# The last feed-forward weight chunks and the low halves of the second attention's weights move from GpSimd to VectorE

**Profile.** The page is one execution under the profiler, slowest core; times in us unless marked ns, Lnnn a source line. Parts: engine busy times, 40 slices in busy tenths (PEclk is TensorE's granted clock), DMA queues, the critical chain, the costliest instruction groups (busy, mean ns, idle before and its releaser), DMA issues.

```text
span 720.9 us, 16231 instructions
## 1 busy us (share of the span) xinstructions
PE 660.1 (92%) x5782; PEld 527.8 (73%) x5782; DVE 548.9 (76%) x1180; ACT 479.7 (67%) x982; POOL 436.0 (60%) x618
## 2 busy tenths in 40 slices
PE   2789999988899999999999999999999999999784
PEld 1567777667788877888888888888888888876442
DVE  3699999999787877676777676676767766766887
ACT  1577877756466576666666666666666666658994
POOL 2378878878877545565656656665656554464500
PEclk9999999999999999999999999999999999999997
DMA  8200003203201000000000100000100000000001
GB/s 282 77 9 9 10 9 117 70 1 106 86 1 38 15 1 2 15 30 9 23 24 17 28 9 25 23 16 16 31 9 16 15 1 3 1 1 1 31 29 60
DMA packets 26019, 22.83 MB, mean 32 GB/s; under 512 B 5041, under 2 KB 24402, under 8 KB 25810
## 3 DMA queue, kind: packets, MB, share of 16 engines
q1 hardware_dynamic: 24160, 20.92, 9.2%
q10 hardware_dynamic: 1778, 0.86, 0.4%
HBM read 19.67 MB, written 2.10 MB: 30 GB/s over the span
## 4 chain that ended last, share of the span: by engine, by line
POOL 38%; issue 26%; PE 15%; DVE 14%; ACT 3%; ACTq 1%; POOLq 1%; DVEq 0%
POOL rstd L734 14%; POOL pr L702 5%; POOL p_n L709 5%; PE banks L1594 2%; POOL w L725 2%; POOL w_raw L722 2%; PE banks L1613 2%; PE banks L1614 2%; DVE h_sum L1093 2%; DVE hid_b L1086 2%; POOL var L732 1%; POOL qk_norm L644 1%; DVE h_magic_b L1091 1%; DVE half L852 1%; POOL hid_lo L671 1%
## 5 line engine op out<-in xcount | busy, mean ns | idle before, releaser
L734 POOL TENSOR_TENSOR rstd<-var,minus_half 128x8 f32<-128x8 f32 x64 | 106.1, 1657 | 5.0
L709 POOL TENSOR_TENSOR p_n<-pr,pinv 128x256 f32<-128x256 f32 x64 | 39.3, 614 | 75.7 <-DVE pinv L1001 75.7
L702 POOL TENSOR_TENSOR pr<-pr,rstd 128x256 f32<-128x256 f32 x63 | 38.6, 613 | 74.1 <-DVE pr L1011 74.0
L1316 ACT ACTIVATE kT<-banks,gk_q 128x512 f32<-128x512 f32 x64 | 44.0, 688 | 49.1 <-PE banks L1755 49.1
L1745 PE MATMUL banks<-m_hi,z_hi 128*128 128x256 f32 x256 | 74.9, 293 | 0.7 <-DVE z_lo L992 0.6
L1745 PE MATMUL banks<-m_hi,z_lo 128*128 128x256 f32 x256 | 72.3, 283 | 0.0
L1745 PE MATMUL banks<-m_lo,z_hi 128*128 128x256 f32 x256 | 72.3, 282 | 0.0
L992 DVE TENSOR_TENSOR z_lo<-banks,z_hi 128x512 fp32r<-128x512 f32 x64 | 43.9, 686 | 29.1 <-ACT z_hi L1301 29.0
L1039 DVE TENSOR_REDUCE sums<-q_sq 128x4 f32<-128x512 f32 x64 | 43.7, 683 | 25.2 <-ACT q_sq L1340 25.2
L1362 ACT ACTIVATE qT<-banks 128x512 f32<-128x512 f32 x64 | 38.2, 597 | 32.9 <-PE banks L1849 32.9
L1007 DVE TENSOR_REDUCE pmax<-banks 128x4 f32<-128x256 f32 x64 | 27.0, 422 | 41.1 <-PE banks L1776 41.0
(11 more groups left out here) (194 smaller groups left out, 2059.2 us busy)
## 6 DMA issues: line engine op xcount, KB each, us to landing
w_raw<-in_L_xattn_Wq SPq DMA_DIRECT2D x4, 512.0 KB, 5.8
wo_raw<-in_L_xattn_Wo SPq DMA_DIRECT2D x1, 2048.0 KB, 9.2
k_ctx<-in_ctx SPq DMA_DIRECT2D x16, 128.0 KB, 2.7
w_raw<-in_L_ffn_w_gating SPq DMA_DIRECT2D x16, 128.0 KB, 2.3
out_x<-x_sb SPq DMA_DIRECT2D x4, 512.0 KB, 2.9
x_sb<-in_x SPq DMA_DIRECT2D x1, 1536.0 KB, 9.3
a_ctx<-in_ctx SPq DMA_DIRECT2D x16, 64.0 KB, 1.8
w_raw<-in_L_xattn_Wk SPq DMA_DIRECT2D x2, 512.0 KB, 9.1
```

The source lines that it names most:

```text
L702: pool.tensor_tensor(pr[:, u % 2, :, :], pr[:, u % 2, :, :], roots_of[:, HC:2 * HC].unsqueeze(2).to_broadcast([P, HC, S]), ALU.mult).then_ ...
L709: pool.tensor_tensor(p_n[:, u % 2, :, :], pr[:, u % 2, :, :], pinv[:, u % 2, :].unsqueeze(2).to_broadcast([P, HC, S]), ALU.mult).then_inc( ...
L734: pool.tensor_tensor(rstd1[:, par, :], var1[:, :], minus_half[:, :].to_broadcast([P, 2 * HC]), ALU.pow).then_inc(root1, 1)
L1316: act.activation(kT[u % 2][:, :, :].rearrange("p h n -> p (h n)"), bank[2][:, :], ACT.Copy, scale=gk_q[:, :]).then_inc(kT_ready, 1)
```

**Starting point.**

| | before |
|---|---|
| time, median of 3 runs | 723.33 us |
| profiled execution, its own time | 722.73 us |
| its span | 720.9 us |
| PE busy | 660.1 us (92%) |
| DVE busy | 548.9 us (76%) |
| ACT busy | 479.7 us (67%) |
| POOL busy | 436.0 us (60%) |
| granted TensorE clock over the span | 0.99 |
| end of VectorE's last row update (L815 to L821) | 174.49 us |
| start of the first group's last down projection | 190.76 us |
| PE / DVE / POOL busy, 185 to 190 us | 3.33 / 4.30 / 4.84 us of 5 |
| PE / DVE / POOL busy, 200 to 210 us | 10.00 / 8.45 / 8.18 us of 10 |
| PE / DVE / POOL busy, 240 to 250 us | 8.77 / 8.36 / 5.87 us of 10 |

**Reference program.**

```python
x = x + _L0_xattn_ref(_layernorm(x), ctx_1024, ...)
# L0 ffn: wq = w.astype(float8_e4m3fn).astype(float32); y = (x @ wq) * scale
h = _layernorm(x)
x = x + qmm(silu(qmm(h, gate_w, gate_scale)) * qmm(h, up_w, up_scale), down_w, down_scale)
# L1 xattn: float32 products q = h @ Wq, k = ctx @ Wk, v = ctx @ Wv, rms-normalised q and k
x = x + _L1_xattn_ref(_layernorm(x), ctx_1024, ...)
x = x + _L1_ffn_ref(_layernorm(x), ...)
```

**Patch.** Chunks 12 to 17 are rounded by VectorE alone, all four operations in a row, each from chunk 13 on one unit later than its magic was made before. VectorE also makes the low halves of the third layer's weights, two units behind, the last two after the loop. The normalisation of tiles 4 to 7 moves on VectorE from between the first two hidden products to after the third one and the last row update. The chunk magic of these chunks leaves its old places, and GpSimd's list keeps `hid_lo` and the row roots.

```diff
--- before.py
+++ after.py
@@ -74,7 +74,7 @@
 PER_J = I0 // W_CHUNK
 W0_ORDER = [PER_J * n + c for c in range(PER_J) for n in range(2 * KD)] + list(range(2 * KD * PER_J, W0_CHUNKS))
 W0_STEPS = (2, 3, 4, 5, 6, 8, 9, 10, 12, 13, 14)
-W0_LATE = W0_CHUNKS - 5
+W0_LATE = W0_CHUNKS - 6
 W_PIECE = 1024
 W_PIECES = W1_COLS // W_PIECE
 NU = NP * NS
@@ -422,6 +422,15 @@
             pool.wait_ge(w0_steps, 2 * n + 1)
             pool.tensor_tensor(w0[:, w0_part(n)], w0_raw[:, w0_part(n)], rnd[:, n % 2, :], ALU.subtract).then_inc(w0_steps, 1)
 
+        def w0_rounded_here(dve, n):
+
+            w0_magic(dve, n)
+            dve.wait_ge(magic_steps, 2 * n + 2)
+            dve.wait_ge(w0_steps, 2 * n)
+            dve.tensor_tensor(w0_raw[:, w0_part(n)], w0_raw[:, w0_part(n)], rnd[:, n % 2, :], ALU.add).then_inc(w0_steps, 1)
+            dve.wait_ge(w0_steps, 2 * n + 1)
+            dve.tensor_tensor(w0[:, w0_part(n)], w0_raw[:, w0_part(n)], rnd[:, n % 2, :], ALU.subtract).then_inc(w0_steps, 1)
+
         def third_order_step(pool, base, y, half, tmp, low):
 
             pool.tensor_tensor(tmp, y, y, ALU.mult).then_inc(newton, 1)
@@ -656,13 +665,6 @@
             run_steps(A_FIRST, A_LAST, step)
 
 
-            def weights_lo(u):
-
-                cols = bass.ds(u * W_CHUNK, W_CHUNK)
-                weights_in(pool, *divmod(u, J0))
-                pool.wait_ge(w1_hi_ready, u + 1)
-                pool.tensor_tensor(w1_lo[:, cols], w1_raw[:, cols], w1_hi[:, cols].bitcast(F32), ALU.subtract).then_inc(w1_lo_ready, 1)
-
             def hidden_lo(u):
 
                 par = u % 2
@@ -674,13 +676,9 @@
             roots(pool, 1, NT - 2 * GT)
             w0_rounded(pool, 11)
             probabilities0(NT - 1)
-            w0_rounded(pool, 12)
             rows_biased(NT - 1)
             hidden_lo(0)
-            weights_lo(0)
             hidden_lo(1)
-            w0_rounded(pool, W0_LATE)
-            weights_lo(1)
 
             def step(g, j, par):
                 u = J0 * g + j
@@ -688,10 +686,7 @@
                     roots(pool, 2, GT * (g - 1))
                 if u == 4:
                     roots(pool, 1, NT - GT)
-                weights_lo(u)
                 hidden_lo(u)
-                if u <= W0_CHUNKS - W0_LATE:
-                    w0_rounded(pool, W0_LATE + u - 1)
             run_groups(J0, step, 2)
 
 
@@ -898,6 +893,13 @@
                 dve.tensor_tensor(c_cT_lo[:, pp, :, :], ctx_bank(p).rearrange("p (a n) -> p a n", a=2),
                                   c_cT_hi[:, pp, :, :].bitcast(F32), ALU.subtract).then_inc(cT_lo, 1)
 
+            def weights_lo(u):
+
+                cols = bass.ds(u * W_CHUNK, W_CHUNK)
+                weights_in(dve, *divmod(u, J0))
+                dve.wait_ge(w1_hi_ready, u + 1)
+                dve.tensor_tensor(w1_lo[:, cols], w1_raw[:, cols], w1_hi[:, cols].bitcast(F32), ALU.subtract).then_inc(w1_lo_ready, 1)
+
             def hidden(u):
 
                 j, par = u % J0, u % 2
@@ -911,20 +913,19 @@
                 lo_of(n, bank[n], fT_hi, fT_lo)
             differences0(NT - 1)
             w0_magic(dve, 11)
-            w0_magic(dve, 12)
             exponential_sums0(NT - 1)
             hidden(0)
-            for r in range(GT, 2 * GT):
-                normal(r, f_xhat, f_xhat_ready, fT_done)
             hidden(1)
-            w0_magic(dve, W0_LATE)
             rows_updated(NT - 2)
+            w0_rounded_here(dve, W0_LATE)
 
             def step(g, j, par):
                 u = J0 * g + j
                 hidden(u)
                 if u == 2:
                     rows_updated(NT - 1)
+                    for r in range(GT, 2 * GT):
+                        normal(r, f_xhat, f_xhat_ready, fT_done)
                 if j == 0 and 0 < g < NG - 1:
                     for r in range(GT):
                         normal(GT * (g + 1) + r, f_xhat, f_xhat_ready, fT_done)
@@ -946,7 +947,8 @@
                 if j == 4 and g > 0:
                     moments(dve, 2, GT * (g - 1), GT)
                 if u <= W0_CHUNKS - W0_LATE:
-                    w0_magic(dve, W0_LATE + u - 1)
+                    w0_rounded_here(dve, W0_LATE + u - 1)
+                weights_lo(u - 2)
                 if j == 5 and g > 0:
                     for r in range(GT):
                         normal(GT * (g - 1) + r, c_xhat, c_xhat_ready, cxT_done)
@@ -974,6 +976,8 @@
                         t = GT * g + 2 * b + r
                         dve.bn_stats(row_bn[:, t, :], x_sb[:, t, :]).then_inc(row_steps, 1)
             run_groups(J0, step, 2)
+            weights_lo(NG * J0 - 2)
+            weights_lo(NG * J0 - 1)
 
             def fold_lo(n):
                 dve.wait_ge(m_hi_ready, n + 1)
```

**Outcome.** The kernel now needs 0.6% more time.

The changed kernel takes 728.16 us (median of 11 runs, 725.11 to 729.78) against 723.23 us before (median of 11 runs beside it, 722.38 to 725.38): plus 4.93 us. The recorded ratio is 1.006, with a 95% interval of 1.0043 to 1.0077: a small loss, but clear of noise. The profiled execution itself took 728.16 us.

A forecast was written before the change was run, and what follows sets the result against it. The prediction took TensorE to bound the kernel, exposed only in the first group of rows; VectorE's chunks end where TensorE's last wait ended, collisions add 2 us, less about 0.5 at the end: plus 1.5, 724.8 us, range 721.4 to 728.2.

The forecast's parts named there:

- TensorE sets the pace and only the first group of rows is exposed: First feed-forward network: TensorE busy without a break from 190 to 240 us; only the first group's waits, 2.7 and 0.7 us, exposed.
- The waits on GpSimd go: First group of rows: TensorE's waits of 2.7 us for a weight chunk and 0.7 us for a low half go.
- The gain at the step into the next layer: End of the first feed-forward network: about 0.5 us less, taken off the forecast loss.
- VectorE's sum: First group, from 174.5 us: normalisations 1.3, chunk 1.6, four units 12.2, normalisations 1.3, ending at 190.9 us; collisions add 2.
- collisions with GpSimd: First group: VectorE's operations meeting GpSimd's 1.29 us operations add by estimate 0.5 us each in four units, 2 us.
- The undisturbed prices: VectorE's times without GpSimd's interference: magic steps about 0.3 us each, 256-column subtraction 0.35, weights' low half 0.35 to 0.4.
- a wait of TensorE was counted as its length: First group: VectorE's 2 us lateness, less about 0.5 us at the end, passed straight into the time as plus 1.5 us.
- The strongest way to the other side: First group: VectorE, with GpSimd nearly idle, meets no collisions and both waits go, for 720.5 us; chance of faster 0.29.

**Why the direction was right and the size was not.**

**The main cause.** Six chunks of fp8 weights went from GpSimd to VectorE, which works its list in order, and two of them landed behind a group of four normalisations. TensorE waits 2.58 and 2.56 us for these two chunks and then runs at half clock for about 3.4 us each time. With only the order changed (both groups of normalisations out of the chunks' way, the same operations on every engine) the kernel took 722.48 us against 723.06 before, where the change took 728.16 against 723.23.

The forecast was 724.8 us (721.4 to 728.2), plus 1.5 us; the change measured plus 4.9. That 728.16 lies inside the range, by 0.04 us, is luck: the sum lacked the half clock, and only the width of the range took it in.

**TensorE sets the pace and only the first group of rows is exposed: right.** From 200 to 240 us TensorE is busy 40.00 of 40 us both before and after, although VectorE's work there rose from 33.0 to 36.1 us and GpSimd's fell from 30.1 to 19.4. From the first down projection to the point behind the step into the next layer the kernel lost 4.93 us, as much as its whole time did.

**The waits on GpSimd go: right, and worth more than said.** They were 2.7 and 0.7 us and are gone. The gain at the step into the next layer was forecast at 0.5 us and measured 0.8 (5.74 us lost ahead of it, 4.93 behind it). With the low halves of the third layer's weights moved alone the kernel took 720.66 against 723.06 us: this half of the change is good by 2.4 us. In its trace 1.2 us of them are won where GpSimd's chunks come sooner, and 0.8 at the step into the next layer, where the wait for GpSimd's last low half is gone.

**VectorE's sum: the collisions mis-sized, one wait missing.** The forecast had VectorE's last chunk ready at 190.9 us plus 2 us for collisions with GpSimd, 0.5 in each of four units, so at 192.9. It was ready at 194.68 (194.26 + 0.42). The undisturbed prices came near: two magic steps 0.28 and 0.29 (0.3 each forecast), an addition and a subtraction 0.43 and 0.42 (0.35), a weights' low half 0.42 (0.35 to 0.4), four normalisations 1.37 (1.3). The forecast's 1.4 us for a chunk is more than its own four terms, which add up to 1.3; measured, the four are 1.42.

But in both of the chunks that mattered one operation was held for the rest of GpSimd's: 1.35 for 0.29 us and 1.44 for 0.42, so 1.06 and 1.02 us; the second group of four normalisations took 2.12 for 1.37, another 0.75, and two more first magic steps (0.56 and 0.72 for 0.28) 0.72 in all. Together 3.55 us where 2 were put. The sum also had no wait of VectorE for TensorE, and there was one of 1.62 us. All the rest took about 15.1 us from the end of the last row update (174.37 us) to this chunk, where the forecast had 16.4: it allowed 1.6 us for a chunk with its gaps, where an undisturbed one took 1.52, and added operations end to end, where their rows overlap by about 0.08 us each. So the two misses, 1.55 and 1.62 us, were in part covered.

The Trainium skill's page "SBUF — State Buffer", section "Who interferes with whom", says that a VectorE instruction with two SBUF inputs, or in a 2-port mode, and a GpSimd instruction that reads SBUF exclude each other, and the later one blocks until the first is finished. The trace agrees for the held addition, which has two inputs in SBUF: it started at 192.79 us, GpSimd's low half ran from 192.68 to 193.94, and the addition ended at 194.23. The held magic step has one such input; it was held alike, from 175.89 to 177.24 beside GpSimd's 175.82 to 177.08, but no row here shows in which mode it ran.

**The step that failed: a wait of TensorE was counted as its length.** The sum carried VectorE's lateness straight to TensorE and stopped there, and its own steps, 2.1 us late less 0.5, give 1.6. In the trace TensorE, idle for 2.58 us, came back with a granted clock of 0.50, and the stretch from its second down projection to the next gate projection took 2.55 us (178.30 to 180.85) where it had taken 1.40 (175.34 to 176.74). This comes back to VectorE too: it then waited 1.62 us for the late up projection, ahead of its third chunk from the end, and so was late again for the sixth. The second idle of 2.56 us brought the half clock a second time. With the waits filled by matmuls whose results nobody reads, the clock stayed at 1.00 and the kernel took 725.14 against 723.06 us: 2.8 us of the 5.7 lost up to the output scaling of the third group of rows were the clock. Of these 1.24 us show up to the start of the sixth down projection, through VectorE's wait for the late up projection (1.62 us, and 0.28 with the waits filled), and 1.55 behind it. The forecast of plus 1.5 us lacked them: with the waits filled and the clock at 1.00, 2.1 us of loss remained. The Trainium skill's page "TensorE: Matmul & The Clock Gate", section "What's actually happening", says that a gate sets the array's clock to one of two rates by how busy it has lately been; the rows at 0.50 behind the idle and at 1.00 with the filled waits agree.

**The strongest way to the other side** was that GpSimd, nearly idle, would not collide, for 720.5 us. It was idle 43.8 us ahead of its low halves and collided all the same: its one operation of about 1.3 us a unit started just ahead of the operations of VectorE that mattered, at 175.82 and 192.68 us. Idle time in sum says nothing of where the rest falls.

**What to carry to other kernels.**

Where the engine that sets the pace waits for one operation in the list of an in-order engine, the place of that operation can count for more than the load: here 5.5 us lay between two orders of the same operations (plus 4.93 and minus 0.58 us against the kernel before). Count a wait of TensorE of the size seen here, 2.3 to 2.6 us, as its length and, where the half clock follows, about 1.4 us more (half of the 2.8 measured for two), and look at the granted clock there. When a change bundles two moves, time each alone: here the low halves alone were worth 2.4 us (720.66 us, the fastest kernel measured), and the chunks with the moved normalisation lost more than the whole, 6.2 us.

**What the runs showed of the hardware that was not expected.**

Idle of 2.3 to 2.6 us was enough for the granted clock to fall to 0.50: in the changed kernel at both waits (2.58 and 2.56 us), with the normalisation of tiles 4 to 7 put back in its old place at the one long wait left (2.56), and with the third layer's low halves left on GpSimd and the rest of the change made at the second (2.30) but not at the first (2.59). In the first group it stayed at 1.00 behind all shorter waits, the longest of 1.67 us in the kernel before. That is no safe bound, as rows just ahead of the first group show. One wait of TensorE of 1.64 us ends there in the changed kernel at 159.07 us, and the clock stays at 1.00. The same wait, in the kernel with both groups of normalisations out of the chunks' way, is followed by the half clock (TensorE's timeline, then busy time by stretch):

```profile
160.15 0.80 PE L1620 MATMUL banks<-xT_hi,w 128*128 128x512 f32 x1 [1.64 <-DVE xT_lo L805]
```

```profile
159.00:160.00 1.00, 0.00 (x0) 0.00 (x0) 1.00 (x2) 0.00 (x0) 1.00 (x3) 0.98 0.00 0
160.00:161.00 1.00, 0.85 (x2) 0.76 (x3) 1.00 (x3) 0.00 (x0) 0.92 (x2) 0.50 0.00 0
```

The kernel with its two long waits filled by matmuls shows the same at 159.81 us, and in the kernel before the change the clock was 0.50 from 153 to 156 us, behind waits of only 1.18 and 0.74 us that end at 150.75 and 152.15. So the length of one wait did not decide; what does stays open. And 20 matmuls more made the changed kernel 2.8 us faster (plus 4.93 us without and plus 2.08 with them, each against the kernel before).
